# Distance products of two steps and two heads as one group of four 32-row tiles, ahead of the score products

## The diff under test

For pairs with decay, the distance products of both steps of a double step and of both heads are issued as one group of four matmuls, each on 32 rows of the array, into the four banks of `psS`, with `start=True`. They come ahead of the score matmuls, which then accumulate. The group waits for `a_exp >= s`, which is the exponential of step s-1, since it writes both halves of `psS`. `ramp`, `onex` and the decay tables are laid out four times in 32 partitions in place of twice in 64. The exponential that inverts the denominators moves from step 2 to step 3 of the following pair in chunks 1 to 3; the normalisation of chunk 1 moves from step 5 to step 3; statistics, deviation and normalisation of four x tiles (12 to 15) move by two steps; in chunk 2 the end of a piece budget is shifted to a gate unit only over distances up to 2 in place of 4.

```diff
@@ build_consts, prep_weights: rows 64*k (k < 2) become rows 32*j (j < 4)
-STAT_AT = {... 36: 12, 44: 13, 52: 14, 60: 15}
-DEV_AT = {... 41: 12, 49: 13, 57: 14, 65: 15}
-XN_AT = {... 42: 12, 50: 13, 58: 14, 66: 15}
+STAT_AT = {... 34: 12, 42: 13, 50: 14, 58: 15}
+DEV_AT = {... 39: 12, 47: 13, 55: 14, 63: 15}
+XN_AT = {... 44: 12, 52: 13, 60: 14, 68: 15}
...
-    if abs(near_ - PIECES_BY[s_]) <= 4 and near_ - PIECES_BY[s_ - 1] >= LEAST:
+    if abs(near_ - PIECES_BY[s_]) <= (4 if s_ >= STEP0[3] else 2) and near_ - PIECES_BY[s_ - 1] >= LEAST:
...
 def inverse_t(c):
-    return 2 if c else 1
+    return 3 if c else 1
 def normalize_t(m):
-    return 1 if direct_den(m) else 5
+    if direct_den(m):
+        return 1
+    return 3 if m < 2 * NPAIR else 5
...
+        def distances(s):
+            c, p, t = STEPS[s]
+            if not pair_is_decay(p):
+                return
+            tensor.wait_ge(a_exp, s)
+            if s == 4:
+                tensor.wait_ge(v_tab, 6)
+            for e in range(2):
+                pre = max(0, 128 * (t + e) - 512 * c)
+                x = 384 + 128 * (4 * c - t - e)
+                for k in range(2):
+                    lo, rows = 1024 * e + 512 * k, slice(64 * e + 32 * k, 64 * e + 32 * k + 32)
+                    tensor.matmul(psS[:, lo + pre:lo + 512],
+                                  onex[rows, 128 * (p // 2):128 * (p // 2) + 128],
+                                  ramp[rows, x + pre:x + 512], start=True, stop=False)
...
         def scores(s):
-                if c == 0 and p == 0:
-                    tensor.wait_ge(v_tab, 6)
...
                 mm = tensor.matmul(psS[:, lo + pre:lo + 512], KT[rows, kt:kt + 128],
-                                   QO[rows, q + pre:q + 512], start=True, stop=not decay)
-            if decay:
-                x = 384 + 128 * (4 * c - t)
-                for k in range(2):
-                    lo, rows = 1024 * (s % 2) + 512 * k, slice(64 * k, 64 * k + 64)
-                    mm = tensor.matmul(psS[:, lo + pre:lo + 512],
-                                       onex[rows, 128 * (p // 2):128 * (p // 2) + 128],
-                                       ramp[rows, x + pre:x + 512], start=False, stop=True)
+                                   QO[rows, q + pre:q + 512], start=not decay, stop=True)
...
             if s + 2 < NSTEP:
+                distances(s + 2)
                 scores(s + 2)
                 scores(s + 3)
```

More of the change, by code:

```diff
@@ L45, in build_consts @@
     part = np.zeros((128, 130), dtype=np.float32)
-    for k in range(2):
-        part[64 * k:64 * k + 3, 0:128] = np.arange(128)
-        part[64 * k + 3:64 * k + 9, 0:128] = -1.0
+    for j in range(4):
+        part[32 * j:32 * j + 3, 0:128] = np.arange(128)
+        part[32 * j + 3:32 * j + 9, 0:128] = -1.0
         for r in range(9):
-            part[64 * k + r, 128] = -1.0 if r % 3 >= 1 else 0.0
-            part[64 * k + r, 129] = -1.0 if r % 3 == 2 else 0.0
+            part[32 * j + r, 128] = -1.0 if r % 3 >= 1 else 0.0
+            part[32 * j + r, 129] = -1.0 if r % 3 == 2 else 0.0
     c["c_part"] = part
@@ L105, in prep_weights @@
     d["logxi"] = np.ascontiguousarray(np.repeat(
-        np.stack([lx[[PAIRS[p][k] for p in range(1, NPAIR, 2)]] for k in range(2)]), 64, axis=0))
+        np.stack([lx[[PAIRS[p][k] for p in range(1, NPAIR, 2)]] for k in (0, 1, 0, 1)]), 32, axis=0))
     return d
@@ L179 @@
 LEAST = 3
-STAT_AT = {2: 4, 4: 5, 6: 6, 7: 7, 12: 8, 16: 9, 20: 10, 24: 11, 36: 12, 44: 13, 52: 14, 60: 15}
-DEV_AT = {5: 4, 7: 5, 9: 6, 11: 7, 15: 8, 19: 9, 23: 10, 27: 11, 41: 12, 49: 13, 57: 14, 65: 15}
-XN_AT = {4: 4, 6: 5, 8: 6, 10: 7, 14: 8, 18: 9, 22: 10, 26: 11, 42: 12, 50: 13, 58: 14, 66: 15}
+STAT_AT = {2: 4, 4: 5, 6: 6, 7: 7, 12: 8, 16: 9, 20: 10, 24: 11, 34: 12, 42: 13, 50: 14, 58: 15}
+DEV_AT = {5: 4, 7: 5, 9: 6, 11: 7, 15: 8, 19: 9, 23: 10, 27: 11, 39: 12, 47: 13, 55: 14, 63: 15}
+XN_AT = {4: 4, 6: 5, 8: 6, 10: 7, 14: 8, 18: 9, 22: 10, 26: 11, 44: 12, 52: 13, 60: 14, 68: 15}
 PART_AT = {5: 12, 7: 13, 9: 14, 10: 15}
@@ L691, in scalar_program @@
         scalar.dma_start(part[:], c_part).then_inc(d_rows, 16)
-        for k in range(2):
-            scalar.dma_start(ramp[64 * k:64 * k + 9, :], c_ramp).then_inc(d_const, 16)
+        for j in range(4):
+            scalar.dma_start(ramp[32 * j:32 * j + 9, :], c_ramp).then_inc(d_const, 16)
         scalar.dma_start(trig[:], c_trig[:, 0:2 * CW]).then_inc(d_trig, 16)
@@ L829, in tables @@
             vector.wait_ge(v_tab, 5)
-            vector.wait_ge(d_const, 32)
+            vector.wait_ge(d_const, 64)
             vector.tensor_copy(onex[:], f).then_inc(v_tab, 1)
```

## The program it belongs to

```python
# x: (8, 2048, 1024); 16 heads of 64; head type = h % 4: bit 0 = distance decay, bit 1 = rotary
xn = _layernorm(x, axis=-1)
q, k, v = heads(xn @ w_qkv)                      # rotary applied to half of the heads
decay = -e * abs(i - j) / exp(log_xi)            # only for heads with e = 1
scores = q @ k.T * dh ** (-0.5) + decay + causal
s = (softmax(scores) @ v) @ w_o
gate = softmax(xn @ gate_w.T)
g = silu(xn @ weight.T + sum_e gate_e * lora_V_e @ (lora_U_e @ xn) / 16)
return x + s * g
```

## The kernel as it stood

| | before |
|---|---|
| median of 3 runs (lowest, highest) | 578.37 us (577.6, 579.92) |
| profiled execution: its time / span of the slowest core | 581.25 us / 579.6 us |
| spans of the eight cores | 573.8 to 579.6 us |
| mean granted TensorE clock of the cores | 0.989 to 0.997 |
| busy, share of the span: PE, ACT, DVE, POOL | 91%, 56%, 60%, 13% |
| chain that ended last: PE, DVE, issue, ACT, DMA | 75%, 9%, 7%, 5%, 2% |
| distance matmuls (L593), 320 of them | 54.5 us busy |
| score matmuls (L587), 640 of them | 102.2 us busy |

### One profiled run, no edit

The page is one execution under the profiler, slowest core; times in us unless marked ns, Lnnn a source line. Parts: engine busy times, 40 slices in busy tenths (PEclk is TensorE's granted clock), DMA queues, the critical chain, the costliest instruction groups (busy, mean ns, idle before and its releaser), DMA issues.

```text
span 579.6 us, 23015 instructions; the slowest of 8 cores (573.8 to 579.6 us)
## 1 busy us (share of the span) xinstructions
PE 528.3 (91%) x9220; PEld 241.8 (42%) x9220; DVE 350.4 (60%) x741; ACT 325.6 (56%) x460; POOL 75.1 (13%) x166
## 2 busy tenths in 40 slices
PE   0789789999989899999999999999999999999993
PEld 0344344444434344444443444444444444444341
DVE  5627987874587564444443436575756766575666
ACT  2212323325657657777776777675766666564750
POOL 1311111110111121113113110101010000101014
PEclk9999999999999999999999999999999999999997
DMA  7999761330111000003707202213323242211004
GB/s 188 167 209 201 141 129 58 75 88 26 20 20 21 19 21 2 3 2 41 109 3 111 42 5 75 77 42 108 111 87 116 77 150 78 77 39 44 5 3 146
DMA packets 29483, 42.54 MB, mean 73 GB/s; under 512 B 16946, under 2 KB 17074, under 8 KB 29124
## 3 DMA queue, kind: packets, MB, share of 16 engines
q1 hardware_dynamic: 24448, 28.84, 17.4%
q0 software_dynamic: 4032, 11.03, 12.5%
q10 hardware_dynamic: 900, 1.21, 0.6%
HBM read 40.03 MB, written 8.39 MB: 84 GB/s over the span
## 4 chain that ended last, share of the span: by engine, by line
PE 75%; DVE 9%; issue 7%; ACT 5%; DMA 2%; DVEq 0%; ACTq 0%; SPq 0%
PE psF L496 44%; PE psS L587 11%; PE psO L613 9%; PE psS L593 4%; PE psO L644 4%; ACT P L784 3%; DMA QO<-x 1%; PE psO L632 1%; DVE oc L957 1%; ACT oc L770 1%; DVE rot L877 1%; DVE stats L839 1%; DVE stats L840 1%; PE psF L497 1%; DVE VA L856 1%
## 5 line engine op out<-in xcount | busy, mean ns | idle before, releaser
L784 ACT ACTIVATE P<-psS 128x1024 bf16<-128x1024 f32 (+1 forms) x320 | 271.8, 893 | 151.9 <-PE psS L587 80.9
L496 PE MATMUL psF<-xnT,wqk 128*32 128x512 bf16 x1536 | 128.5, 391 | 8.3 <-DVE QO L887 3.5
L497 PE MATMUL psF<-xnT,wqk 128*32 128x512 bf16 x512 | 128.0, 391 | 0.0
L1128 POOL TENSOR_SCALAR_AFFINE_SELECT P<-P 128x256 bf16<-128x256 bf16 x128 | 52.5, 423 | 466.0 <-ACT P L784 465.9
L587 PE MATMUL psS<-QO,KT 64*128 64x512 bf16 (+3 forms) x640 | 102.2, 349 | 7.6 <-ACT P L784 7.2
L613 PE MATMUL psO<-P,VA 128*32 128x512 bf16 (+3 forms) x1272 | 87.0, 348 | 5.8 <-DVE oc L957 5.3
L496 PEld LDWEIGHTS psF<-xnT,wqk 128*32 128x32 bf16 x1536 | 49.1, 98 | 73.6 <-issue 36.6
L496 PE MATMUL psF<-wqk,xnT 128*32 128x512 bf16 x768 | 64.5, 380 | 0.9 <-DVE wv L906 0.9
L496 PE MATMUL psF<-wv,xnT 128*32 128x512 bf16 x768 | 62.1, 380 | 2.4 <-DVE KT L887 2.4
L497 PE MATMUL psF<-wqk,xnT 128*32 128x512 bf16 x256 | 64.1, 380 | 0.0
L497 PE MATMUL psF<-wv,xnT 128*32 128x512 bf16 x256 | 61.8, 380 | 0.0
(11 more groups left out here) (117 smaller groups left out, 652.8 us busy)
## 6 DMA issues: line engine op xcount, KB each, us to landing
wv<-x SPq DMA_DIRECT2D x12, 512.0 KB, 3.7
y<-wv SPq DMA_DIRECT2D x24, 256.0 KB, 2.1
QO<-x SPq DMA_DIRECT2D x8, 512.0 KB, 6.0
KT<-x SPq DMA_DIRECT2D x8, 512.0 KB, 7.3
wqk<-w_qk POOLq DMA_DIRECT2D x8, 512.0 KB, 21.7
wv<-w_v POOLq DMA_DIRECT2D x2, 1024.0 KB, 24.8
wqk<-w_ffT POOLq DMA_DIRECT2D x8, 256.0 KB, 7.5
wqk<-w_o POOLq DMA_DIRECT2D x8, 256.0 KB, 7.3
```

The source lines that it names most:

```text
L496: tensor.matmul(out[lo:lo + 32, :], weights[:, lo:lo + 32], moving, start=start, stop=stop)
L497: return tensor.matmul(out[96:128, :], weights[:, 96:128], moving, start=start, stop=stop)
L784: scalar.activation(dst[:, :, pre:512], src[:, :, pre:512], AF.Exp, bias=-M0, scale=0.125).then_inc(a_exp, 1)
L1128: gpsimd.affine_select(blk, blk, pattern=[[0, 2], [1, 128]], base=0, channel_multiplier=-1, compare_op=ALU.is_ge, fill=0.0).then_inc(p_mas ...
```

## Expected

The prediction took TensorE's matmul issue order to set the time (busy 91% of the span, 75% of the chain of waits). Fewer passes -4.5 us and waits in chunk 2 +9 us summed to +4.5 us: 582.5 us, range 573 to 589 us.

## Measured

Run time went up by 0.84%.

| | before | changed |
|---|---|---|
| median (lowest, highest) | 578.37 us (577.6, 579.92) | 583.72 us (582.33, 583.91) |
| profiled execution: its time / span | 581.25 / 579.6 us | 582.33 / 580.7 us |
| spans of the eight cores | 573.8 to 579.6 us | 577.6 to 580.7 us |

The changed kernel is slower: ratio 1.0084, 95% interval 1.0062 to 1.0105, so 3.6 to 6.1 us. The difference between the profiled executions, 1.1 us, is smaller because that of the kernel before was above its median and that of the changed kernel was its lowest.

A forecast was written before the change was run, and what follows sets the result against it.

The forecast's parts named there:

- The loop in chunk 2: Decay pairs of chunk 2: exponentials, group and scores loop in 2.9 us against a 2.38 us double step, +9 us.
- TensorE stays the limit in chunk 1: Decay double steps of chunk 1 counted among the 56 of 80 limited by TensorE, gaining 0.12 us each.
- 4.5 us gained by fewer passes, in chunks 0, 1 and 3: Decay double steps: grouped distance products save 0.12 us in each of 56, about -5 us, less on the diagonal: -4.5 us.
- 0.12 us in each of 56 double steps: Per decay double step: 0.21 us lost by four matmuls side by side, about 0.1 us added by a tile-shape change.
- The moved operations cost and gain nothing: Inverse of the denominators falls into ScalarE's gap and costs nothing; moved x tiles are worth nothing readable.
- The other side: Group costs no shape change, chunk 2 exponentials run further ahead: about 12 us gained, 4 us waits, 570 us; faster: 0.3.

## Review

### Why the time came out near the prediction, and two of its terms did not

A chunk is 512 queries, the four chunks follow each other, and a double step is two tiles of 128 keys for one pair of heads. Decay pairs have distance products, plain pairs have none.

The main cause of the slower time is the wait of the group. The four distance products write both halves of the score tile, so they wait for the exponentials of both steps, where the first score matmul had waited for the first one alone. Score matmuls and exponentials then take turns in place of overlapping. With that wait alone added to the kernel before, and every matmul as before, it took 589.4 us against 579.2 us. With the old form of the distance products in chunk 2 alone, the changed kernel took 574.65 us, and chunk 2 fell from 125.2 to 116.4 us.

The forecast was 582.5 us, slower, and 583.7 us was measured. Point by point:

- **The loop in chunk 2: right.** The prediction put the loop of exponentials, group, scores and exponentials at 2.9 us, against 2.4 us of matmul work, and the loss at 9 us. The loop measured 2.95 us. Of its terms, the way from the exponentials to the group was put at 0.2 us and took 0.14 us, and the group was put at 0.25 us and took 0.32 us; these two cancel. Against the kernel that has only the moved operations, chunk 2 of the changed kernel is 9.0 us longer (125.2 less 116.2 us). The shares were not all as foreseen. In a decay pair the six double steps add 0.56, 0.20, 0.56, 0.54, 0.46 and -0.22 us: the second took 2.78 us and not 2.4 us without the group. That is 8.4 us in four pairs, and some 0.6 us came in the plain pairs.
- **TensorE stays the limit in chunk 1: wrong.** The prediction booked a gain there without having read a double step of a decay pair in chunk 1. Those took 2.4 to 2.7 us once the moved operations were in, under the loop; the group made the first two of them 2.96 and 2.95 us. Chunk 1 is 92.1 us in the changed kernel and 88.4 us with the moved operations alone: 3.7 us lost.
- **4.5 us gained by fewer passes, in chunks 0, 1 and 3: wrong in sign.** Only chunk 3, where a double step mostly takes over 3 us, gains: 209.8 against 211.7 us with the moved operations alone, 1.9 us. Chunk 0 gains nothing (96.1 against 96.0 us). The three chunks together lose 1.9 us. The working was loose too: 0.12 us in each of 56 double steps is 6.7 us, where the prediction wrote 5 us and then 4.5 us. The 0.12 us itself was nearly right: in chunk 3, from the first of the distance and score matmuls to the next piece, it is 0.87 us after 0.96 us, so 0.09 us. The group of four starts 0.33 us before the scores that follow it, where a pass of two 64-row matmuls took 0.22 us. So of the 0.43 us of two such passes 0.10 us is saved. The Trainium skill, page "TensorE: Matmul & The Clock Gate", section "Measured speedup vs the span model", gives a speed-up of 3.07 for four row tiles of 32 rows. Four 512-column passes of 0.215 us in a row would take 0.86 us by an estimate from this trace, 2.6 times the 0.33 us of the group; this is lower than that figure, with the change of shape behind the group included. The Trainium skill, page "TensorEngine Tiling (Array Packing)", section "Key Properties", says that a change of tiling mode drains the engine; the 0.11 us by which the group exceeds a pass agree with a cost of that kind, but no run here takes it apart.
- **The moved operations cost and gain nothing: wrong, the largest miss.** Alone they made the kernel 7.3 us faster (571.96 against 579.2 us). With only the inverse of the denominators one step later it took 575.3 against 579.3 us. The prediction asked only whether the 0.62 us of the inverse would fit into the gap that the change makes on ScalarE. It did not ask what the inverse cost before: it stood between the two exponentials of a double step and held up the second one, and with it the scores that wait for that one. They came 0.84 us after the scores of the step before, and 0.45 us with the inverse moved. This acts in the 16 pairs of chunks 1 and 2; in chunk 3 ScalarE has no such inverse. The other moves, without the inverse, gain 1.5 to 3.9 us. In the traces 2.0 us of it is in chunk 1, in the pairs whose x-tile operations moved, where TensorE's longest waits for a VectorE copy fall from 1.65 and 1.71 to 0.85 us. Another 0.7 us is one double step of chunk 2 that got three pieces less. The earlier normalisation gained nothing in the pairs where it moved alone.
- **The other side, 570 us by a group without a change of shape and exponentials far ahead, did not come.** The scores start 0.33 us after the group and not 0.22 us, and the group waits 0.61 us for the exponentials in a double step of chunk 2.

So it was partly luck that the time was near, because two errors cancelled: some 6 us too good on the passes in chunks 0, 1 and 3, and 7 us too bad on the moves. By chunks, the group costs 9.0 and 3.7 us and gains 1.9 us; the moves gain 3.8, 3.1 and 0.2 us. That leaves +3.7 us in chunks 1 to 3 (427.1 less 423.4 us), of 5.3 us between the medians; the rest lies in the start, the tail and the scatter of the runs. The timed runs tell it without the traces: the moved operations have the ratio 0.9873, the group on top of them 1.0084 / 0.9873 = 1.0214, and the group without them 1.0207. Within their intervals of 0.2 to 0.4% the two halves of the change add up. Inside chunk 2 they do meet: without the group the inverse costs time in the third double step of a decay pair (2.73 against 2.40 us), and with the group in the second (3.50 against 2.98 us).

What the form of the group costs, beside its wait, is small and of both signs: with the group alone, and no moved operations, chunk 2 was 129.0 us, and with the wait alone 126.4 us, since in a loop bound by the wait the first exponential starts 0.88 us after the first matmul in place of 0.76 us; in chunk 3 it was 209.8 against 212.1 us.

### What to carry to other kernels

When matmuls are joined into one group, the group takes on the latest wait of all that it writes; add up the loop through that wait (exponentials, matmul, exponential) and compare it with the work of the stage, stage by stage, before counting a pass saved. A small operation can cost most between two operations that others wait for, and little or nothing behind the last of them; when a diff moves one, price its old place too. A net change of zero in a stage is no sign that nothing happened there.

### What was not expected of the hardware

Moving one exponential of 0.62 us by one step in each of 16 pairs, on an engine that is busy for 56% of the span, was worth 4 us; its idle time is not where the second exponential of a double step needs it. Four matmuls of 32 rows and 512 columns kept the next shape from starting for 0.33 us, half as long again as a pass of two 64-row matmuls at 0.22 us. In the loop bound by waits TensorE stood idle for 0.45 to 0.72 us in five of the six double steps of the decay pair shown in chunk 2, and its granted clock did not fall for that: from 225 to 350 us it was 1.00, the higher of its two levels (2.4 GHz), on all eight cores, with TensorE busy for 111.8 of 125 us. In the kernel before it was 1.00 there too (225 to 344 us), with 113.6 to 114.0 of 119 us busy.
